# Norm statistics on ScalarE, a third pair of score stacks and new instruction orders in a fused attention and recurrence kernel

### What is the reference?

```python
# block 0, per sample: C = 128 channels, T = 256 positions, 16 heads of 8
q, kv = (x + pos).T, (ctx + pos).T                 # 256 x 128
q, kv = layer_norm(q), layer_norm(kv)              # over 128 channels, eps 1e-5
attn = softmax((q @ Wq) (kv @ Wk).T / sqrt(8)); r = (attn @ (kv @ Wv)) @ Wo + q
out = gelu(layer_norm(r) @ W1 + b1) @ W2 + b2 + r  # norm over 128 channels
# block 1, per sample: 128 positions, E = 256 channels, 32 heads of 8
xn = ln(x); sx = shifted(xn) - xn                  # norm over 256 channels
x5 = xn + sx * (maa_stack + tanh((xn + sx * maa_x) @ maa_w1) @ maa_w2)   # five mixtures
w = exp(-exp(time_decay + tanh(x5[1] @ decay_w1) @ decay_w2))
r, k, v, g = x5[3] @ Wr.T, x5[0] @ Wk.T, x5[2] @ Wv.T, silu(x5[4] @ Wg.T)
for t: out_t = r_t (u k_t v_t + s); s = k_t v_t + w_t * s                # 8 x 8 state a head
x = x + (headnorm(out) * gn_w + gn_b) * g @ Wo.T   # norm over the 8 of a head
xn2 = ln(x); xk, xr = xn2 + sx2 * ffn_k, xn2 + sx2 * ffn_r               # norm over 256 channels
x = x + sigmoid(xr @ Wr2.T) * (relu(xk @ Wk2.T)**2 @ Wv2.T)
```

### Which lines change?

It has five parts.

1. **Statistics.** `hsq` becomes two ScalarE passes with an accumulated output (the sum of squares), and the sum over them on DVE goes. `norm1` goes; a new ACT step `mean1` makes two accumulated passes over `x1` (the negated mean, then the sum of the squared deviations), `mean2` does so for `x2`. The scaling and epsilon of `var_h`, `var_r` and `var_o` move to POOL, right ahead of the power that uses them.
2. **Epsilon as a column.** `sqa` and `attsq` are squared with a scale of C^-1/2 and S1^-1/2 and have one more column that holds epsilon, set once; the sum on DVE then gives the variance with epsilon, and the scaling steps at 969 and 1117 go.
3. **Three score stacks.** `q_stack` and `k_stack` get a third buffer (and a third `ones` and `clear`); `stack.n` waits for `scores` of n - 3.
4. **Shared tiles.** `mixed` has one buffer instead of two, `rr` one; `ctxn` is the same tile as `ctxq`, `fn` as `nrm_h`, `pe_tab` as `y`. So `mix.n` waits for the readers of n - 1, `ctxq.n` for `wo` of n - 1, `nrm_h.n` for `ffn1` of n - 1, and the tanh of `kk.n` for `y` of n - 1.
5. **New orders** of all five engines and new bank numbers.

```diff
-        sqa = sb("sqa", [128, 4, 128])
+        sqa = sb("sqa", [128, 4, 129])
...
-        q_stack = two("q_stack", [128, UNITS, T], BF16)
-        k_stack = two("k_stack", [128, UNITS, T], BF16)
+        q_stack = several(3, "q_stack", [128, UNITS, T], BF16)
+        k_stack = several(3, "k_stack", [128, UNITS, T], BF16)
...
-        mixed = two("mixed", [128, 5, 2, NT])
+        mixed = sb("mixed", [128, 5, 2, NT])
...
-                        if n >= 2:
-                            sp.wait_ge(s_score_t, (n - 1) * UNITS)
+                        if n >= 3:
+                            sp.wait_ge(s_score_t, (n - 2) * UNITS)
...
-                    act.activation(flat(hsq[:, :, :]), bank("ht", n)[:, 0:T], ACT.Square).then_inc(s_hsq, 1)
+                    for j in range(2):
+                        ins = act.activation(junk[0][:, j * 128:(j + 1) * 128], bank("ht", n)[:, j * 128:(j + 1) * 128], ACT.Square,
+                                             accum_out=hss[p][:, j:j + 1])
+                    ins.then_inc(s_hsq, 1)
...
+                if op == "mean1":
+                    act.wait_ge(s_x1, n + 1)
+                    if n >= 2:
+                        act.wait_ge(s_xh1, n - 1)
+                    act.activation(junk[1][:, :], x1[n % 4][:, :], ACT.Identity, scale=-1.0 / E, accum_out=mean_r[p][:, :]).then_inc(s_mean1, 1)
+                    act.wait_ge(s_mean1, n + 1)
+                    if n >= 1:
+                        act.wait_ge(s_var1, n)
+                    act.activation(junk[1][:, :], x1[n % 4][:, :], ACT.Square, bias=mean_r[p][:, :], accum_out=ss_r[:, :]).then_inc(s_ss1, 1)
...
+                    pool.wait_ge(s_ss1, n + 1)
+                    pool.tensor_scalar(var_r[:, :], ss_r[:, :], 1.0 / E, EPS, ALU.mult, ALU.add).then_inc(s_var1, 1)
...
-                    dve.tensor_reduce(ssa[p][:, :], sqa[:, :, :], AX.X, ALU.add).then_inc(s_ssa, 1)
-                    dve.wait_ge(s_ssa, n + 1)
...
-                    dve.tensor_scalar(var_a[p][:, :], ssa[p][:, :], 1.0 / C, EPS, ALU.mult, ALU.add).then_inc(s_var, 1)
+                    dve.tensor_reduce(var_a[p][:, :], sqa[:, :, :], AX.X, ALU.add).then_inc(s_var, 1)
...
-                if op == "norm1":
-                    dve.wait_ge(s_x1, n + 1)
-                    dve.bn_stats(stats[:, :], x1[n % 4][:, :]).then_inc(s_norm1, 1)
-                    dve.wait_ge(s_norm1, 2 * n + 1)
-                    dve.bn_aggr(mean_r[p][:, :], stats[:, :]).then_inc(s_norm1, 1)
```

More of the change, by code:

```diff
@@ L343, in build @@
          s_hback, s_fn, s_ffn1, s_gelu, s_ffn2, s_x1, s_table) = (sem("s_h_" + n) for n in (
-             "score_t probs sum sums sums_T rden ctxq ctxq_T ctxn wo res turn sq ss var rstd nrm back fn ffn1 gelu ffn2 x1 table").split())
-        (s_norm1, s_edge1, s_var1, s_rstd1, s_xh1, s_xh1_T, s_xt1, s_sx1, s_xx1, s_maa1, s_tanh1, s_maa2, s_mix, s_mixed0, s_mixed1, s_mixed2,
+             "score_t probs sum sums sums_T rden ctxq ctxq_T ctxn wo res turn sq var rstd nrm back fn ffn1 gelu ffn2 x1 table").split())
```

204 lines of the change are left out of this document (110 added, 94 removed), and 166 rows, old and new, of tables (BANKS, ORDER).

### Where does the old version spend its time?

The page is one execution under the profiler, slowest core; times in us unless marked ns, Lnnn a source line. Parts: engine busy times, 40 slices in busy tenths (PEclk is TensorE's granted clock), DMA queues, the critical chain, the costliest instruction groups (busy, mean ns, idle before and its releaser), DMA issues.

```text
span 381.4 us, 6560 instructions
## 1 busy us (share of the span) xinstructions
PE 289.6 (76%) x2324; PEld 195.3 (51%) x2324; DVE 288.5 (76%) x484; ACT 195.6 (51%) x380; POOL 139.0 (36%) x108
## 2 busy tenths in 40 slices
PE   5274459987889957978985997986799776964854
PEld 4163113455567634844664664565556665742542
DVE  2275991298588989888999797889856699768653
ACT  4154028859943863586336687463594551321231
POOL 5043000011026090636514507157202946098530
PEclk9998557999999999898999899999899995975699
DMA  8724300212034132140204021400005031040000
GB/s 255 291 66 116 95 2 23 65 27 58 2 99 109 57 74 69 31 111 23 77 1 128 0 52 50 108 18 1 16 2 139 2 90 34 15 124 0 0 17 28
DMA packets 22752, 23.59 MB, mean 62 GB/s; under 512 B 3520, under 2 KB 20544, under 8 KB 22592
## 3 DMA queue, kind: packets, MB, share of 16 engines
q1 hardware_dynamic: 22288, 19.42, 19.4%
q10 hardware_dynamic: 432, 3.75, 2.5%
HBM read 14.64 MB, written 2.10 MB: 44 GB/s over the span
## 4 chain that ended last, share of the span: by engine, by line
issue 26%; PE 20%; POOL 19%; DVE 16%; ACT 7%; DMA 7%; SPq 4%; POOLq 0%; DVEq 0%; ACTq 0%
POOL hrs L926 11%; DVE top L989 6%; POOL v_rep L915 4%; PE bank L456 3%; DMA W<-in_weights 3%; PE bank L542 3%; SPq L419 3%; PE pair L530 2%; POOL rkp L907 2%; PE bank L607 2%; DMA q_stack<-guard_t 1%; PE pair L510 1%; PE bank L463 1%; POOL rstd_o L937 1%; DVE mixed L1076 1%
## 5 line engine op out<-in xcount | busy, mean ns | idle before, releaser
L989 DVE TENSOR_REDUCE top<-pair 128x4 f32<-128x1024 f32 x64 | 75.8, 1218 | 12.7 <-PE pair L510 12.6
L741 ACT ACTIVATE probs<-pair 128x1024 f32<-128x1024 f32 x64 | 62.7, 1024 | 15.7 <-PE pair L530 13.5
L926 POOL TENSOR_TENSOR hrs<-hvar,mhalf 128x32 f32<-128x32 f32 x8 | 48.5, 6062 | 44.5 <-DVE hvar L1117 44.5
L915 POOL TENSOR_TENSOR v_rep<-v_rep,rk 128x1016 f32<-128x1016 f32 x16 | 39.8, 2485 | 0.0
L1097 DVE TENSOR_TENSOR_SCAN st<-decay,v_rep 128x1024 f32<-128x1024 f32 x16 | 39.2, 2456 | 0.1
L510 PE MATMUL pair<-k_stack,q_stack 62*128 62x256 bf16 x256 | 27.4, 306 | 15.2 <-DVE top L989 9.4
L456 PE MATMUL bank<-mixed,W 128*128 128x128 f32 x256 | 36.7, 295 | 1.7 <-DVE mixed L1076 1.5
L542 PE MATMUL bank<-probs,v_pad 128*32 128x256 f32 x512 | 35.5, 401 | 0.8 <-ACT probs L741 0.8
L456 PEld LDWEIGHTS bank<-mixed,W 128*128 128x128 f32 x256 | 33.2, 204 | 5.6 <-issue 5.2
L530 PE MATMUL pair<-q_stack,k_stack 64*128 64x256 bf16 x256 | 25.2, 294 | 6.4 <-DMA q_stack<-guard_t 3.6
L885 POOL TENSOR_TENSOR rstd_h<-var_h,mhalf 128x2 f32<-128x2 f32 x8 | 6.0, 744 | 62.7 <-DVE var_h L1020 62.6
(11 more groups left out here) (141 smaller groups left out, 600.3 us busy)
## 6 DMA issues: line engine op xcount, KB each, us to landing
v_rep<-values SPq DMA_DIRECT2D x16, 511.5 KB, 5.6
W<-in_weights ACTq DMA_DIRECT2D x1, 3520.0 KB, 11.7
q_stack<-parts SPq DMA_DIRECT2D x48, 64.0 KB, 2.0
k_stack<-parts SPq DMA_DIRECT2D x48, 64.0 KB, 2.0
xin<-in_x SPq DMA_DIRECT2D x8, 128.0 KB, 2.5
xin<-in_ctx SPq DMA_DIRECT2D x8, 128.0 KB, 2.7
values<-vt SPq DMA_DIRECT2D x8, 128.0 KB
out<-yo SPq DMA_DIRECT2D x8, 128.0 KB, 1.7
```

Source lines behind the costliest of these rows:

```text
L741: act.activation(flat(probs[(n * UNITS + part) % PROBS][:, :, :]), flat(pair("scores", n, part)[:, :, :]), ACT.Exp, scale=SCORE_SCALE).the ...
L915: pool.tensor_tensor(v_rep[p][:, states, :, 1:NT], v_rep[p][:, states, :, 1:NT], rk[p][:, 1, None, :, 0:NT - 1].broadcast_to([128, 4, 2, N ...
L926: pool.tensor_tensor(hrs[:, :, :].rearrange("p h g -> p (h g)"), hvar[:, :], mhalf[:, :], ALU.pow).then_inc(s_hrs, 1)
L989: dve.tensor_reduce(top[p][:, :, :, part].rearrange("p j e -> p e j"), pair("top", n, part)[:, :, :].rearrange("p (e j) t -> p e j t", e=2 ...
```

### What were the times without the change?

| what | value |
|---|---|
| median of 3 runs | 382.35 us (381.9 to 382.7) |
| the profiled execution, its own time | 383.16 us |
| its span, first to last instruction | 381.4 us |
| TensorE busy | 289.6 us (76%), 2324 matmuls |
| VectorE busy | 288.5 us (76%) |
| ScalarE busy | 195.6 us (51%) |
| GpSimd busy | 139.0 us (36%) |
| mean granted TensorE clock | 0.905 |

### What happened to the run time?

The kernel now needs 4.5% less time.

| | before | changed |
|---|---|---|
| median | 382.52 us (381.9 to 382.86, 4 runs) | 366.06 us (363.13 to 369.67, 4 runs) |
| profiled execution | 383.16 us | 369.67 us |

The ratio is 0.9546, its 95% interval 0.9481 to 0.9611: 17.4 us (14.9 to 19.9) less. Over all executions of this document, ten of the changed kernel and 37 of the kernel before, the medians are 368.3 and 383.2 us, 14.9 apart. By either count the change gains 15 to 17 us.

What follows compares the result with a forecast made beforehand. VectorE led with TensorE right behind; afterwards TensorE would bound the middle. Head -2.3, middle -16.1, tail +0.5 sum to -17.9: 365.3 us profiled, 364.5 us median; own range 358 to 371, with rivals 352 to 377.

Steps and rivals of the forecast that it cites:

- Head: Start to first row maximum: spread_u.0 moved behind nrm.1 frees dev.0, back.0 starts near 19.2 us; 2.3 us gained.
- VectorE's load: Statistics and scalings leaving VectorE: 19.9 us plus 2.1 of hand-overs, net 21.7 us less, 17.7 of it in the middle.
- ScalarE's load: New accumulated passes on ScalarE: 2.0 us more per sample, 16 in all; up to 9.8 more if accumulator output costs.
- a sign of error: ScalarE's accumulated passes taking 600 ns or more, or having an extra instruction beside each, would show the prediction wrong.
- GpSimd: 24 scalings of one or two columns at about 0.2 us, 4.8 us more on an engine at 44%.
- A norm's chain: Statistics now on ScalarE and GpSimd: about 0.45 us longer per norm, covered in the middle; 0.5 us in the tail.
- Third stack: After the second sample's maxima: top.2 can start about 60 us and fill most of VectorE's 15.3 us standing idle.
- The sum: Middle, 58.3 to 340 us: TensorE keeps 235.9 us, becomes the bound at 89% share; 265.6 us, 16.1 less.
- Shared tiles: Waits for the previous sample's readers of mix, wo, ffn1 and y tiles are already covered by the orders; cost nothing.
- my second rival: Middle: a web of short waits, not VectorE's load, set the pace; TensorE reaches only 85%, about 376 us; chance 0.14.
- TensorE filled to 92%: Middle: third stack lets maxima and softmax alternate, TensorE reaches 92%, about 354 us; chance 0.18.
- GpSimd locked out: Norm statistics: VectorE steps block GpSimd's SBUF reads, 2.03 us a collision; 12 on the path give 389 us; chance 0.07.

Runs made afterwards that it cites:

- the two experiments on `spread_u`: Kernel before with spread_u.0 moved behind nrm.1: 380.04 us, ratio 0.9918; changed kernel with it back at the head of VectorE's list: 375.25 us, ratio 0.9751.
- this run: Changed kernel with channelwise products summed over half their inner dimension, one matmul instead of two: 368.51 us, ratio 0.9658 to the kernel before.
- The load added: Changed kernel with both 256-channel norms' statistics back on VectorE, ScalarE's passes and GpSimd's scalings for them left out: 377.05 us, ratio 0.9832 to the kernel before.
- the load taken away: Row maxima over 128 of 256 columns: in the changed kernel 358.69 us, ratio 0.9367; in the kernel before 374.68 us, ratio 0.9785.
- The run with old lists: Kernel before with its own lists, two stacks and double tiles, plus all new statistics, means inserted in ScalarE's list: 421.57 us, ratio 1.1003.

### Why was the prediction right, and where its reasons were not?

The forecast of 364.5 us is 1.6 us from the median of 366.06, and 3.8 from that of all ten executions, 368.3; the range holds both. Step by step:

- **Head: 2.3 us forecast, 3.2 measured.** `dev.0` near 7: 7.17. `nrm.0` done near 16.1: 15.7. `back.0` near 19.2: 19.52, 1.95 us earlier than before, and the third fill is hidden. Then the first maximum comes at 34.47, not 35.3. The move alone, in the old lists, gives 2.76 us of it. That the gain is the move's is shown by the two experiments on `spread_u`. That it grows behind `back.0` because the later `dev` steps are earlier too (`dev.2` at 19.77 instead of 21.54, `dev.3` at 21.78 instead of 24.33) fits the trace and isn't shown by a run.
- **VectorE's load.** 19.6 us of work and 2.1 of hand-overs forecast; the busy time fell by 19.5, to 269.0. The 211 us expected in the middle are 211.7. The sum is exact, though some steps moved against each other: `sx` takes 828 ns on average (415 before), `xkr` 411 (551 before).
- **ScalarE's load: 16 us forecast, 19.7 measured**, between the two ends I gave. The passes cost what their rows said, and each has the extra instruction that I had priced at the upper end:

```profile
L764 ACT ACTIVATE junk<-bank 128x128 bf16<-128x128 f32 x16 | 4.2, 273 | 0.1
L795 ACT ACTIVATE junk<-x,mean_r 128x256 bf16<-128x256 f32 x8 | 4.1, 508 | 0.3
L791 ACT ACTIVATE junk<-x 128x256 bf16<-128x256 f32 x8 | 3.3, 414 | 1.3 <-DVE x L1062 1.3
L764 ACT ACTIVATION_READ_ACCUMULATOR junk<-bank 128x1 f32 x16 | 3.3, 206 | 0.0
```

  The five kinds of passes (L804 is like L795, L800 like L791) add up to 19.0 us and replace 3.1 of `hsq`: 15.9, the 16 forecast. The third fill is 1.8, which I had counted in the head and left out of this sum. That leaves 2.0 us for the 48 reads, whose own durations are 9.3: they run beside their passes (in the tail's rows a read starts at 355.04, its pass ends at 355.14, and the read outlasts it by 0.09 us; 48 times that is 4.3, the upper end). My text had named this instruction as a sign of error. It is there, at a fifth to a half of the price I had given it.
- **GpSimd.** 24 scalings at 0.2 us, 4.8 us; they take 10.5. Yet its busy time rose by just 4.8. Long instructions of VectorE held up the scalings, and the powers behind them less than before. Of these three norms' scalings and powers three take over 2 us; each started 0.14 to 0.23 us behind a VectorE scan, as here, and ended within 0.34 us of the scan's end:

```profile
330.73 2.28 DVE L1130 TENSOR_TENSOR_SCAN st<-decay,v_rep 128x1024 f32<-128x1024 f32 x1
...
330.96 2.39 POOL L975 TENSOR_TENSOR rstd_o<-var_o,mhalf 128x1 f32<-128x1 f32 x1
...
L928 POOL TENSOR_SCALAR var_r<-ss_r x8: 190/422/2123, 85.2 to 295.8; 128x1 f32<-128x1 f32 x8
...
L975 POOL TENSOR_TENSOR rstd_o<-var_o,mhalf x8: 550/552/2388, 159.1 to 356.2; 128x1 f32<-128x1 f32 x8
```

  The mean of `rstd_o` was 1304 ns and is 795. The excess over an undisturbed instruction (mean less median for the powers of the three norms, less the 190 ns minimum for the scalings, times 8) was 9.8 us before and is 9.8 now: other instructions were held up, not more.
- **A norm's chain** 0.45 us forecast, 0.60 measured; the tail 0.5 forecast, 0.8 measured.
- **Third stack.** `top.2` near 60 us forecast, 62.04 measured, and the idle time was filled. My step judged it by this place; the run with two stacks shows five.
- **The sum.** 265.6 us forecast for the middle's work, 271.1 measured in the profiled execution of 369.67 us, 265.7 in the run without the scalings, profiled at 363.84. TensorE's share came out in both, 88.2 and 88.4% against 88.8, and in the second its busy time as well (235.0 against 235.9). The 5.5 us between forecast and the first belong to that long execution, in which TensorE was busy 4.1 us longer for the same products.
- **Shared tiles.** Forecast at nothing. In the changed kernel's trace no idle time ahead of the instructions that write `mixed`, `ctxq` or `nrm_h` is put down to a reader of these tiles; they were never undone alone.

**The step that failed** is the reason under this number: TensorE keeps its 235.9 us "and becomes the bound", with VectorE, 79% busy, able to keep up. It has the share right, and not what follows from it. If VectorE had slack, 12 us more on it would have been absorbed; they cost 5.5 to 11. If TensorE's work set the pace, less of it should have paid; it gave nothing, its share fell to 85.4% instead, though the lower clock blurs this run. And a shorter VectorE alone should have gained in the old lists too; in the placement tried it lost 37 us. A busy share can't tell a bound from a consequence. What the runs show in its place is nearer to my second rival's mechanism, the web of short waits, without its price: five lists, each in fixed order, in which an instruction that waits holds all behind it. The load added cost a larger part of itself (half to all of 12 us) than the load taken away gave back (7 to 10 of 30); the two sat at different steps, so this is what these two runs show and no rule. That no single engine sets the pace is what I conclude from this; how much of it is TensorE's clock stays open. That rival's 376 us was wrong because I took the waits as given, while the change made all lists anew for the new load.

The number was partly luck. I took one of four stretches of the old kernel, the busiest, as what the new lists would reach everywhere, and they reached just that. Nothing I had read showed that it would be so.

Not shown: what the three stacks bring in lists made for two; what the shared tiles cost, as they were never undone alone; and how the 14 us of gain outside the head divide between the new division of work and the new order. The run with old lists says that the new division of work gains nothing in them as it was placed; the new order with the two 256-channel norms' statistics back on VectorE still stands some 6 us under the kernel before, of which 3 are the head's.

**The other rivals.** TensorE filled to 92% (354 us): the middle stayed at 88%, and only with 30 us of VectorE's work gone did the time reach 358.69. GpSimd locked out (389 us): VectorE waited 7.4 us for the powers of the three norms (`xh_o` 3.3, `nrm_h` 2.5, `xh` 1.6; before 2.5 in all), 2.1 of them in the tail, and the run without scalings gains nothing. The Trainium skill ("SBUF — State Buffer", section "SBUF: two separate sides") says that of a VectorE instruction with two SBUF inputs and a GpSimd instruction that reads SBUF whichever starts first keeps the shared port for its whole length, and the other one waits. The trace agrees in both directions: the longest `rstd_o` takes 2388 ns where its median is 552, beside a VectorE scan that began 0.23 us ahead of it, and VectorE's `sx` takes 1.99 us instead of its median of 0.42 at 157.02, where a GpSimd product had begun at 156.39 and ran 2.34 us.

### What carries over to other kernels?

Where every engine runs a fixed list, the busy times say how much could be won, and the lists decide whether it is. Moving work to an idle engine without making the lists anew can cost more than the work (here, in the one placement tried, 37 us for 19.7 us less on VectorE). Ask of every moved step what stands behind it in its new queue while it waits. To find out whether an engine is the bound, add to its load and take from it: only where both show in full in the end time is it one. Look at the granted clock of each such run, and repeat the unchanged kernel beside it, since its own scatter (here 10 us) can be as large as the answer. A single step at the head that waits for a late transfer is worth looking for first: one word in a list gave some 3 us, kept to the end.
